# Shorter key ranges, and row sums spread by two rounded matmuls instead of one fp32 matmul

## The chip, the cores and the metric

The kernel runs on all 8 cores of one Trainium2 chip. Each core computes its own rows of the output, and the cores do not talk to each other. The metric is the device time in microseconds of the slowest core.

## The reference

The model has two layers over 1024 tokens of width 256. Layer 0 is the part that matters here: `s * silu(g)`, where `s` is a causal attention with normalised heads ("a" below) and `g` a block with a second causal attention ("b") and eight experts. Both attentions have 16 heads of 128 that share 4 key and value heads.

```python
scores = jnp.einsum('bhqd,bhkd->bhqk', q, k) / jnp.sqrt(jnp.float32(D))
causal = jnp.triu(jnp.ones((s, s), dtype=bool), k=1)
scores = jnp.where(causal, -jnp.inf, scores)
weights = jax.nn.softmax(scores, axis=-1)
attn = jnp.einsum('bhqk,bhkd->bhqd', weights, v)
...
return jnp.einsum('bsd,od->bso', attn, w_o)
```

A query needs no key behind its own position. In layer 1 a token sees 64 tokens back and the first 32. So each core computes 212 query rows of layer 0: the 32 front rows, and 180 body rows that begin 116 rows after those of the core before it.

## The kernel before

The same program runs on every core, with other rows and masks. Layer 0's attentions run first (`layer0_attentions`), then its experts, then layer 1.

**Groups and tiles.** There are 8 groups: 4 key heads of attention "b", then 4 of attention "a". Each group has 7 query tiles, in the order 0, 1, 2, 3, front, 4, 5. A body tile is 30 query rows times 4 heads, so 120 rows; the front tile is 32 times 4, so 128 rows against 128 keys. Every body tile is computed against all 1024 keys (8 blocks of 128), and the mask hides what a query must not see. `ORDER`, `LAG` and the tables `PRODUCT`, `ROPE`, `TURN`, `SPLIT` and `STAT` fix by hand what each engine does in step s, one step per tile; s runs over 56 tiles, with a lead and a tail. Below, "step 0" to "step 6" is s modulo 7. All matrix products but a few run as three matmuls of rounded halves (`split3`, L61).

**One tile.** In step s TensorE computes the scores of tile s into the one score bank `psS` (`score`, L699); it may start when the masked maximum of tile s-1 has been taken (`negmax`). VectorE adds the mask, writes the result to `pr` and takes the row maximum in one operation (`masked`, L1004). ScalarE takes the exponential and the row sum `rs` (`power`, L853). Two steps later TensorE transposes the block (`turn`, L714), in batches of four blocks to a bank; ScalarE writes the rounded high half (`high`), VectorE the rest (`low`).

**Parts.** Two body tiles make a part, and the front tile belongs to the third part of its group. Two steps after a part's last tile, that is in steps 3, 5 and 1, VectorE takes the reciprocals of the row sums (`reciprocals`, L1022) and GpSimd writes them on a diagonal (`diagonal`, L1150). One step later, in steps 4, 6 and 2, TensorE multiplies the probabilities with the values (`values`, L725), 8 blocks, and then the diagonal with a matrix of ones, which puts each reciprocal on all partitions (L743 and L744). ScalarE copies that out (`sums`), and VectorE multiplies it in (`scaled`).

**What stands beside it.** The same steps compute the heads of a later group: products on TensorE (`multiply`, steps 0, 1, 3, 4, 5 and 6), copies on ScalarE, for attention "a" also statistics and normalisation (`statistics`, `head_rstd`, `mean`, `normalise`), then `rope` on VectorE and `add` on GpSimd (steps 1, 3, 4 and 5), and the transposes of the heads at the end of TensorE's steps 2, 4, 5 and 6 (`turn_heads`, L689). In step 4 TensorE also projects the group before (`project`, L747). All engines work their instructions in the order written. VectorE's order in a step is: `heads_low`, `add_out`, `mean`, `scaled`, `rope`, `reciprocals`, `masked`, `low`, `statistics`. GpSimd's is: `diagonal`, `head_rstd`, `add`, then splits of weights and values. The queue of SyncE only issues loads.

## Time and profile before

| | us |
|---|---|
| median of 3 runs | 634.53 (632.3 to 664.2) |
| the profiled execution | 633.29 |
| its span, slowest core | 631.5 (all cores 624.8 to 631.5) |
| TensorE busy | 546.0 (86%) |
| VectorE busy | 371.3 (59%) |
| ScalarE busy | 310.7 (49%) |
| GpSimd busy | 245.7 (39%) |

The profile shows the slowest core of one execution. A busy time is the union of an engine's instructions. Durations of matmuls are modelled and overlap, so the price of a matmul in a row of matmuls is the distance between two starts. A bracket behind an instruction gives the idle time of its engine just before it, and what ended it. "PEclk" is the granted TensorE clock, 1.00 for 2.4 GHz and 0.50 for 1.2.

### The profile page before, as it was taken

The page shows a single profiled execution, that of the slowest core. Times are in us where ns is not written, and L with a number is a line of the kernel's source. Part 1 is how long each engine was busy: PE and PEld are TensorE (multiplying, and loading weights), DVE is VectorE, ACT ScalarE, POOL GpSimd, SP SyncE. Part 2 cuts the span into 40 slices and gives each one's busy share as a digit, 9 for nine tenths or more (in the row PEclk, how much of TensorE's full clock was granted, in tenths as well). Part 3 has the DMA queues.
Part 4 walks back from the last instruction along what each step waited for, and adds up shares of the span by engine and source line. Part 5 has one row for each costly group of instructions (what it writes and reads, how often), then busy time and mean ns, then how long its engine had stood idle before and what let it go on. Part 6 is the DMA issues. An engine that isn't in the chain of part 4 may idle for free. (4 is left out here: it accounts for less than half of the span.)

```text
span 631.5 us, 9948 instructions; the slowest of 8 cores (624.8 to 631.5 us)
## 1 busy us (share of the span) xinstructions
PE 546.0 (86%) x3300; PEld 471.5 (75%) x3300; DVE 371.3 (59%) x1015; ACT 310.7 (49%) x771; POOL 245.7 (39%) x301
## 2 busy tenths in 40 slices
PE   1767899999989889898889859999999859789994
PEld 0665788988879778796778749999999824567772
DVE  4674678566776767867766426655555445245541
ACT  2645577574785776765745404444344201224451
POOL 1123557344485584754641101322323214212330
PEclk9968799999999999999899988999999979559998
DMA  7560100200202002010010118965555072000000
GB/s 196 99 170 18 34 1 2 85 1 19 66 2 84 2 1 85 1 34 1 2 33 1 34 56 290 324 204 183 173 194 166 14 205 80 2 1 1 0 2 14
DMA packets 21921, 45.44 MB, mean 72 GB/s; under 512 B 2423, under 2 KB 14079, under 8 KB 21871
## 3 DMA queue, kind: packets, MB, share of 16 engines
q1 hardware_dynamic: 21871, 44.81, 23.1%
q8 instruction: 27, 0.44, 0.3%
q14 instruction: 23, 0.19, 0.1%
HBM read 44.59 MB, written 0.22 MB: 71 GB/s over the span
## 5 line engine op out<-in xcount | busy, mean ns | idle before, releaser
L1613 PE MATMUL e_psU<-e_xt,e_w_raw 128*128 128x212 f32 x448 | 91.4, 350 | 0.0
L1613 PEld LDWEIGHTS e_psU<-e_xt,e_w_raw 128*128 128x128 f32 x448 | 79.9, 195 | 0.3
L858 ACT ACTIVATE l_pr<-l_pr,l_nm 120x1024 f32<-120x1024 f32 (+1 forms) x56 | 58.5, 1045 | 40.2 <-DVE l_nm L1013 40.1
L866 ACT ACTIVATE l_pth<-l_psP 128x480 fp32r<-128x480 f32 (+1 forms) x104 | 51.5, 543 | 41.0 <-PE l_psP L722 40.4
L1782 POOL TENSOR_TENSOR e_gl<-e_gf,e_gh 128x212 fp32r<-128x212 f32 x56 | 35.9, 642 | 90.5 <-ACT e_gh L1671 90.5
L1019 DVE TENSOR_TENSOR l_ptl<-l_psP,l_pth 128x480 fp32r<-128x480 f32 (+1 forms) x104 | 60.7, 621 | 9.4 <-ACT l_pth L866 9.2
L63 PE MATMUL l_psS<-l_kh,l_qh 128*120 128x512 f32 (+1 forms) x104 | 45.4, 437 | 23.1 <-DVE l_nm L1013 23.1
L1013 DVE CUSTOM_DVE_ANT_0 l_pr<-l_psS,g_mask 120x1024 f32<-120x1024 f32 x48 | 58.2, 1212 | 5.3 <-PE l_psS L65 5.1
L63 PE MATMUL l_psJ<-l_wh,l_xh 128*128 128x256 f32 (+2 forms) x148 | 51.2, 346 | 7.9 <-ACT l_vraw L826 6.8
L63 PE MATMUL l_psO<-l_pth,l_vh 128*128 128x240 f32 (+1 forms) x192 | 56.0, 292 | 1.9 <-DVE l_ptl L1019 1.9
L65 PE MATMUL l_psO<-l_pth,l_vl 128*128 128x240 f32 (+1 forms) x192 | 53.8, 280 | 0.0
L64 PE MATMUL l_psO<-l_ptl,l_vh 128*128 128x240 f32 (+1 forms) x192 | 53.7, 280 | 0.0
L1665 ACT ACTIVATE e_th<-e_psU 128x212 f32<-128x212 f32 x56 | 19.4, 347 | 68.6 <-PE e_psU L1613 68.6
L722 PE MATMUL l_psP<-g_ident,l_pr 120*128 120x120 f32 x392 | 50.4, 270 | 0.0
L1161 POOL TENSOR_SCALAR l_diag<-g_ident,l_rr 120x120 f32<-120x120 f32 x48 | 27.5, 584 | 58.6 <-DVE l_rr L1028 58.6
L1705 DVE SCALAR_TENSOR_TENSOR e_th<-e_th,e_psU 128x212 f32<-128x212 f32 x56 | 20.9, 374 | 49.6 <-ACT e_th L1665 49.5
L722 PEld LDWEIGHTS l_psP<-g_ident,l_pr 120*128 120x128 f32 x392 | 44.8, 143 | 6.1 <-issue 0.2
L65 PE MATMUL l_psJ<-l_wh,l_xl 128*128 128x256 f32 (+2 forms) x148 | 46.7, 316 | 0.0
L64 PE MATMUL l_psJ<-l_wl,l_xh 128*128 128x256 f32 (+2 forms) x148 | 46.5, 314 | 0.0
L1534 POOL TENSOR_SCALAR l_pr<-l_pr,l_rr 120x212 f32<-120x212 f32 (+1 forms) x28 | 21.8, 777 | 54.6 <-DVE l_rr L1464 54.5
L63 PEld LDWEIGHTS l_psS<-l_kh,l_qh 128*120 128x120 f32 (+1 forms) x104 | 19.4, 187 | 30.1 <-issue 26.7
L64 PE MATMUL l_psS<-l_kl,l_qh 128*120 128x512 f32 (+1 forms) x104 | 41.0, 394 | 0.0
(231 smaller groups left out, 1416.7 us busy)
## 6 DMA issues: line engine op xcount, KB each, us to landing
e_w_raw<-in_w_experts SPq DMA_DIRECT2D x28, 768.0 KB, 4.3
kvc_w_raw<-in_w_experts SPq DMA_DIRECT2D x4, 768.0 KB, 11.8
c_raw<-in_w_qkv_c SPq DMA_DIRECT2D x5, 512.0 KB, 7.1
l_wraw<-in_w_qkv_b SPq DMA_DIRECT2D x4, 512.0 KB, 6.8
l_woraw<-in_w_o_b SPq DMA_DIRECT2D x4, 512.0 KB, 3.8
l_wraw<-in_w_qkv_a SPq DMA_DIRECT2D x4, 512.0 KB, 5.1
l_woraw<-in_w_o_a SPq DMA_DIRECT2D x4, 512.0 KB, 3.6
l_pr<-in_x SPq DMA_DIRECT2D x2, 512.0 KB, 3.6
```

The source lines that it names most:

```text
L63: pe.matmul(out, wh, xh, start=start, stop=False)
L64: pe.matmul(out, wh, xl, start=False, stop=False)
L65: return pe.matmul(out, wl, xh, start=False, stop=stop)
L722: mm = pe.transpose(psP[f % NPB][:, j * r:(j + 1) * r], pr[0:r, s % NPR, y * P:(y + 1) * P], G["ident"][0:r, 0:r])
L858: act.activation(x, x, ACT.Exp, scale=-1.0, bias=nm[0:r, c:c + 1], accum_out=rs[0:r, s:s + 1]).then_inc(probs, 1)
L866: act.activation(split_probs(pth, s, b), bank_of(s, b), ACT.Copy).then_inc(pt_hi, 1)
L1013: dve.tensor_tensor_reduce(out=pr[0:r, s % NPR, 0:n], in0=psS[0:r, 0:n], in1=m, scale=-1.0, scalar=BIG, op0=ALU.add, op1=ALU.min, accum_ou ...
L1019: dve.tensor_tensor(split_probs(ptl, s, b), bank_of(s, b), split_probs(pth, s, b).bitcast(F32), ALU.subtract).then_inc(pt_lo, 1)
L1161: x = pool.tensor_scalar(diag[0:ROWS, c:c + ROWS], G["ident"][0:ROWS, 0:ROWS], rr[0:ROWS, f:f + 1], None, ALU.mult)
L1534: pool.tensor_scalar(x, x, rr[0:r, s:s + 1], None, ALU.mult).then_inc(shares, 1)
L1613: mm = pe.matmul(psU[n % NU][:, j * NS:(j + 1) * NS], W.raw[:, i % W.ring, c:c + P], xt[:, k, :], start=k == 0, stop=k == KT - 1)
L1782: pool.tensor_tensor(gl[:, n % G4, :], gf[:, n % G4, :], gh[:, n % G4, :].bitcast(F32), ALU.subtract).then_inc(g_lo, 1)
```

## The change

Body tiles are computed against fewer keys. With 1024 tokens and 30 rows per tile, the last core's tiles 0 to 5 need 874, 904, 934, 964, 994 and 1024 keys. `keys_of` gives 896, 904, 964, 964, 1024 and 1024, for all cores. The scores, the mask and the exponential take that many columns; tile 0 loses its eighth block. The transposes of a cut block write fewer rows, and its products with the values contract over fewer. In the first part the eighth block's products cover tile 1 alone, and the eighth block is now multiplied before the seventh.

The reciprocals go onto two diagonals, a rounded high part and the rounded rest. VectorE copies the reciprocal with rounding and subtracts, with a drain between; GpSimd writes both diagonals for a whole part in one operation of 2 x 2 x 120 columns (and one of 2 x 128 for the front tile). TensorE multiplies them with rounded ones in two accumulating matmuls that cover the front too. All 128 partitions take part, so the row sums are set to one at the start.

```diff
+    def keys_of(s):
+        if is_front(s):
+            return P
+        x = tiles[s][1]
+        return (NT - 1) * P if needed(x) <= (NT - 1) * P else needed(x // PT * PT + PT - 1)
     def batches_of(s):
-        return [[0]] if is_front(s) else [list(range(b, b + 4)) for b in range(0, NT, 4)]
+        blocks = -(-keys_of(s) // P)
+        return [[0]] if is_front(s) else [list(range(b, min(b + 4, blocks))) for b in range(0, blocks, 4)]
...
-                for k in range(0, 256 if is_front(s) else T, 512):
-                    e = min(256 if is_front(s) else T, k + 512)
+                n = 256 if is_front(s) else keys_of(s)
+                for k in range(0, n, 512):
+                    e = min(n, k + 512)
...
-                        mm = pe.transpose(psP[f % NPB][:, j * r:(j + 1) * r], pr[0:r, s % NPR, y * P:(y + 1) * P], G["ident"][0:r, 0:r])
+                        n = block_rows(s, y)
+                        mm = pe.transpose(psP[f % NPB][0:n, j * r:(j + 1) * r], pr[0:r, s % NPR, y * P:y * P + n], G["ident"][0:r, 0:r])
...
-                for y in range(NT):
-                    lo = 0 if with_front(q) and y == 0 else FROWS
-                    c = 0 if lo == 0 else main(y)
+                for y in (*range(NT - 2), NT - 1, NT - 2):
+                    skip = sum(keys_of(s - PT + 1 + j) <= y * P for j in range(PT)) * ROWS
+                    lo = 0 if with_front(q) and y == 0 else FROWS + skip
+                    c = 0 if lo == 0 else main(y) + skip
+                    n = block_rows(s, y)
...
-                if with_front(q):
-                    pe.matmul(psP[f % NPB][:, 0:FROWS], G["ones"][0:FROWS, :], diag[0:FROWS, 0:FROWS], start=True, stop=True)
-                pe.matmul(psP[f % NPB][:, FROWS:COLS], G["ones"][0:ROWS, :], diag[0:ROWS, FROWS:COLS], start=True,
-                          stop=True).then_inc(filled, 1)
+                lo = 0 if with_front(q) else FROWS
+                for part in range(2):
+                    mm = pe.matmul(psP[f % NPB][:, lo:COLS], ones[:], diag[:, part, lo:COLS], start=part == 0, stop=part == 1)
+                mm.then_inc(filled, 1)
...
-                if with_front(q):
-                    f = s - PT
-                    dve.reciprocal(rr[0:FROWS, f:f + 1], rs[0:FROWS, f:f + 1])
-                dve.reciprocal(rr[0:ROWS, s - PT + 1:s + 1], rs[0:ROWS, s - PT + 1:s + 1]).then_inc(recip, 1)
+                t = slice(s - PT if with_front(q) else s - PT + 1, s + 1)
+                dve.reciprocal(rr[:, t], rs[:, t])
+                dve.drain()
+                dve.tensor_copy(rparts[:, t, 0], rr[:, t])
+                dve.drain()
+                dve.tensor_tensor(rparts[:, t, 1], rr[:, t], rparts[:, t, 0].bitcast(F32), ALU.subtract).then_inc(recip, 1)
...
-            dve.memset(G["ones"][:], 1.0)
+            dve.memset(rs[:], 1.0).then_inc(cleared, 1)
             dve.memset(G["logits"][:], 0.0)
             dve.memset(mv[:], 0.0)
+            dve.memset(G["ones"][:], 1.0)
             dve.drain()
+            dve.tensor_copy(ones[:], G["ones"][:]).then_inc(cleared, 1)
...
-                for j in range(PT):
-                    c, f = FROWS + j * ROWS, s - PT + 1 + j
-                    x = pool.tensor_scalar(diag[0:ROWS, c:c + ROWS], G["ident"][0:ROWS, 0:ROWS], rr[0:ROWS, f:f + 1], None, ALU.mult)
-                x.then_inc(diag_s, 1)
+                pool.tensor_tensor(diag[:, :, FROWS:COLS].rearrange("p c (t n) -> p c t n", t=PT), eye(PT, ROWS),
+                                   wide(slice(s - PT + 1, s + 1), PT, ROWS), ALU.mult).then_inc(diag_s, 1)
```

## Rows read from the trace of the kernel before

**Rows 1.** Stretches: length; PE, PEld, DVE, ACT, POOL busy; PEclk, DMA share, GB/s.
```profile
71.00:310.00 239.00, 221.81 (x1538) 196.33 (x1538) 170.08 (x447) 162.32 (x362) 139.37 (x167) 1.00 0.08 25
310.00:313.40 3.40, 3.40 (x18) 3.40 (x17) 1.88 (x7) 3.40 (x9) 1.68 (x3) 0.50 0.01 2
```

**Rows 2.** Waits, 55 to 370 us: total us, times, longest.
```profile
PE l_psS L63 <- DVE l_nm L1013: 23.1, 18, 3.9
```

**Rows 3.** Timeline of VectorE, steps 5 and 1: start us, us, operation.
```profile
198.55 0.15 DVE L1028 RECIPROCAL l_rr<-l_rs 120x2 f32<-120x2 f32 x1
198.62 1.20 DVE L1013 CUSTOM_DVE_ANT_0 l_pr<-l_psS,g_mask 120x1024 f32<-120x1024 f32 x1
199.75 0.08 DVE L1013 DVE_READ_ACCUMULATOR2_ANT l_nm<- 120x1 f32 x1
...
214.15 0.16 DVE L1027 RECIPROCAL l_rr<-l_rs 128x1 f32<-128x1 f32 x1
...
214.28 1.20 DVE L1013 CUSTOM_DVE_ANT_0 l_pr<-l_psS,g_mask 120x1024 f32<-120x1024 f32 x1
```

**Rows 4.** Timeline of TensorE: first scores of steps, transposes of step 2.
```profile
199.98 0.47 PE L63 MATMUL l_psS<-l_kh,l_qh 128*120 128x512 f32 x1
...
215.64 0.46 PE L63 MATMUL l_psS<-l_kh,l_qh 128*120 128x512 f32 x1 [1.53 <-DVE l_nm L1013]
...
221.97 0.66 PE L696 MATMUL l_psP<-g_ident,l_m 128*128 128x128 f32 x4 [0.38 <-POOL l_m L1136]
...
227.51 0.36 PE L63 MATMUL l_psS<-l_kh,l_qh 128*128 128x256 f32 x1 [1.24 <-DVE l_nm L1013]
...
297.46 0.46 PE L63 MATMUL l_psS<-l_kh,l_qh 128*120 128x512 f32 x1 [2.68 <-DVE l_nm L1013]
...
309.10 0.36 PE L63 MATMUL l_psS<-l_kh,l_qh 128*128 128x256 f32 x1 [2.44 <-DVE l_nm L1013]
```

**Rows 5.** Timeline of TensorE: prices of transposes, value products and row sums.
```profile
197.39 0.98 PE L722 MATMUL l_psP<-g_ident,l_pr 120*128 120x120 f32 x8
...
336.61 0.33 PE L65 MATMUL l_psO<-l_pth,l_vl 128*128 128x368 f32 x1
336.77 0.28 PE L63 MATMUL l_psO<-l_pth,l_vh 128*128 128x240 f32 x1
336.89 0.27 PE L64 MATMUL l_psO<-l_ptl,l_vh 128*128 128x240 f32 x1
...
346.67 0.57 PE L744 MATMUL l_psP<-l_diag,g_ones 120*128 120x240 f32 x2
347.08 3.62 PE L755 MATMUL l_psP<-l_woraw,l_o 128*122 128x256 f32 x16
```

**Rows 6.** Line 1013, the mask: count; ns least/median/most; first, last start.
```profile
L1013 DVE CUSTOM_DVE_ANT_0 l_pr<-l_psS,g_mask x48: 1199/1212/1225, 54.5 to 355.1; 120x1024 f32<-120x1024 f32 x48
L1013 DVE CUSTOM_DVE_ANT_0 l_pr<-l_psS,g_front x8: 279/282/287, 73.8 to 343.6; 128x128 f32<-128x128 f32 x8
```

**Rows 7.** The chain of waits: two tiny operations, a drain between.
```profile
558.29 0.17 DVE l_g L350
...
558.53 0.17 DVE l_val L352
```

**Rows 8.** Timeline of GpSimd: the diagonals of step 5, and a two-operand operation.
```profile
198.80 1.14 POOL L1161 TENSOR_SCALAR l_diag<-g_ident,l_rr 120x120 f32<-120x120 f32 x2 [2.81 <-DVE l_rr L1028]
...
206.21 1.27 POOL L1140 TENSOR_TENSOR l_wl<-l_wraw,l_wh 128x512 fp32r<-128x512 f32 x1
```

**Rows 9.** Timeline of VectorE, the start of the program.
```profile
4.38 1.40 DVE L909 BATCH_NORM_STATS2 l_st<-l_pr 128x6 f32<-128x256 f32 x4 [3.31 <-DMA l_pr<-in_x]
```

**Rows 10.** Timeline of VectorE, step 1 of the last group.
```profile
332.61 1.23 DVE L1013 CUSTOM_DVE_ANT_0 l_pr<-l_psS,g_mask 120x1024 f32<-120x1024 f32 x1 [0.54 <-PE l_psS L65]
```

**Rows 11.** Timeline of VectorE: the same split of weights at two places.
```profile
61.37 3.35 DVE L945 SCALAR_TENSOR_TENSOR l_wl<-l_wraw,l_lnw,l_wh 128x512 fp32r<-128x512 f32 x2 [2.54 <-ACT l_wh L791]
...
98.61 1.48 DVE L945 SCALAR_TENSOR_TENSOR l_wl<-l_wraw,l_lnw,l_wh 128x512 fp32r<-128x512 f32 x2 [1.41 <-ACT l_wh L791]
```

More of the change, by code:

```diff
@@ L447, in with_front, with needed, block_rows @@
         return q % NPART == NPART - 1
+    def needed(x):
+        return T - (QT - 1 - x) * QB
+    def keys_of(s):
[3 more added lines that the diff above has]
+        return (NT - 1) * P if needed(x) <= (NT - 1) * P else needed(x // PT * PT + PT - 1)
     def batches_of(s):
-        return [[0]] if is_front(s) else [list(range(b, b + 4)) for b in range(0, NT, 4)]
+        blocks = -(-keys_of(s) // P)
+        return [[0]] if is_front(s) else [list(range(b, min(b + 4, blocks))) for b in range(0, blocks, 4)]
+    def block_rows(s, y):
+        return min(P, keys_of(s) - y * P)
     def main(y):
@@ L484, in layer0_attentions @@
         nm, rs, rr = S.sb("nm", [P, 2 * NPR]), S.sb("rs", [P, S_]), S.sb("rr", [P, S_])
-        diag, rsum = S.sb("diag", [P, COLS]), S.sb("rsum", [P, COLS])
+        diag, rsum = S.sb("diag", [P, 2, COLS], F32R), S.sb("rsum", [P, COLS])
+        rparts, ones = S.sb("rparts", [P, S_, 2], F32R), S.sb("ones", [P, P], F32R)
         o, woraw = S.sb("o", [P, REP, NS]), S.sb("woraw", [P, REP, HID])
@@ L731, in values @@
                     pe.wait_ge(o_out, q)
-                for y in range(NT):
-                    lo = 0 if with_front(q) and y == 0 else FROWS
-                    c = 0 if lo == 0 else main(y)
-                    ph, pl = (x[:, q % 2, c:c + COLS - lo] for x in (pth, ptl))
-                    mm = split3(pe, psO[:, lo:COLS], vh[:, u, y, :], vl[:, u, y, :], ph, pl, y == 0, y == NT - 1)
+                for y in (*range(NT - 2), NT - 1, NT - 2):
[3 more added lines that the diff above has]
+                    n = block_rows(s, y)
+                    ph, pl = (x[0:n, q % 2, c:c + COLS - lo] for x in (pth, ptl))
+                    mm = split3(pe, psO[:, lo:COLS], vh[0:n, u, y, :], vl[0:n, u, y, :], ph, pl, y == 0, y == NT - 2)
                 mm.then_inc(pv, 1)
@@ L853, in power @@
             def power(s):
-                r, n = rows_of(s), P if is_front(s) else T
+                r, n = rows_of(s), keys_of(s)
                 act.wait_ge(negmax, s + 1)
@@ L857, in power @@
                 c = s % (2 * NPR)
+                if s == 0:
+                    act.wait_ge(cleared, 1)
                 act.activation(x, x, ACT.Exp, scale=-1.0, bias=nm[0:r, c:c + 1], accum_out=rs[0:r, s:s + 1]).then_inc(probs, 1)
@@ L1004, in masked @@
             def masked(s):
-                r, n = rows_of(s), P if is_front(s) else T
+                r, n = rows_of(s), keys_of(s)
                 dve.wait_ge(scores, s + 1)
@@ L1010, in masked @@
                 j = 0 if is_front(s) else (QT - 1 - tiles[s][1]) * QB
-                m = G["front0"][0:r, 0:n] if is_front(s) else G["mask0"][:, j:j + T]
+                m = G["front0"][0:r, 0:n] if is_front(s) else G["mask0"][:, j:j + n]
                 c = s % (2 * NPR)
@@ L1152, in diagonal @@
                 s = last_of[q]
+                if q == 0:
+                    pool.wait_ge(ident_in, 16)
                 pool.wait_ge(recip, q + 1)
```

10 lines of the change are left out of this document (7 added, 3 removed).

## The prediction

> **What bounds the kernel now.** The chain that ended last covers only the last layer, so I read the stage that the change touches, the layer-0 attention (about 55 to 370 us), by the table of stretches first: TensorE is busy 221.81 of 239.00 us at full clock [rows 1]. That looks like a TensorE bound. The list of waits then says who holds it: score matmuls waited 23.1 us, 18 times, for VectorE's masked maximum [rows 2]. The third view, the timelines, shows where. A group is seven tiles, steps 0 to 6. VectorE runs `reciprocals` in steps 1, 3 and 5, between `rope` and `masked`, and the next score (steps 2, 4, 6) starts when that mask is done: TensorE idles 1.53 us before step 2 and 1.24 us before step 4, and in step 6 it starts 0.15 us after the maximum is read (199.75 + 0.08, then 199.98), with no room [rows 3, 4]. In groups whose steps also prepare normalised heads, the transposes at the end of step 2 wait for a GpSimd sum (0.38 us) [rows 4], which itself hangs on VectorE's step 1. So in these groups the chain leaves TensorE from the mask of step 5 to the mask of step 3; only from the score of step 4 to the projection at its end does TensorE set the pace.
>
> **The change, part by part.**
> *Scores and transposes.* Tiles 0 to 3 of a group lose 128, 120, 60 and 60 of 1024 keys. The 368-column matmul is followed after 0.16 us, a 240-column one after 0.12 [rows 5]: 0.43 ns a column. Three matmuls each give 0.17, 0.15, 0.08 and 0.08 us in steps 0 to 3. One transpose of 48 goes, in step 2: eight take 0.98 us with one latency in it, so 0.10. The other cut blocks still stream 120 rows, so they give nothing.
> *Values.* In step 4 block 7 of the first part streams 120 instead of 240 columns. No row has 120; per matmul between 0 and 0.12 us, and I take the column price, 0.05, so 0.15 for three. The order of blocks 6 and 7 moves no wait.
> *Row sums.* The fp32 matmul of 240 columns takes 0.41 us (346.67 to 347.08) [rows 5]; with the front's 128 columns, by the same price, 0.63. Two rounded ones take 2 x 0.12 or 2 x 0.16. Saved: 0.17 in steps 4 and 6, 0.31 in step 2.
> TensorE in all: step 0 0.17, step 1 0.15, step 2 0.49, step 3 0.08, step 4 0.32, step 6 0.17, so 1.38 us a group and 11.0 in eight.
> *Masks.* 1212 ns for 1024 columns, 282 for 128 [rows 6], so 1.04 ns a column: 0.13, 0.12, 0.06, 0.06 us less in steps 0 to 3. The exponentials shrink too, but the transposes that need them come two steps later; nothing.
> *Reciprocals.* Today the mask starts 0.07 us after the reciprocal, or 0.13 with the front's second one [rows 3]. After, a reciprocal, a drained copy and a drained subtraction come before it. Tiny operations with a drain between start 0.24 us apart [rows 7]; so 0.24 + 0.24 + 0.07 = 0.55, which is 0.47 more in steps 3 and 5 and 0.42 in step 1. Bounds: 0.15 more if the two only issue (0.07 each), 0.70 if each also pays its neighbour's end. I take 0.47, since those rows are of this size and kind.
> *Diagonals.* One GpSimd operation of 480 columns replaces two of 120 (1.14 us) [rows 8]. A two-operand one of 512 took 1.27 [rows 8], so about 1.2, or 1.9 with the front. The upper bound is the scalar form's 4.8 ns a column, 2.3 and 3.5 us. GpSimd waits 2.81 us for the reciprocal in step 5 and TensorE reads the diagonal a step later; nothing, or 0.4 us in step 1 of four groups at the upper bound, 1.7 us.
> *Start.* The memset of the row sums and the rounded copy of the ones end while VectorE waits 3.31 us for the first x [rows 9]; nothing. The two new semaphore waits come long after.
>
> **The sum.** In the four groups with head statistics, step 4 gives 0.32; step 1 costs 0.42 - 0.12 = 0.30, step 3 0.47 - 0.06 = 0.41, step 5 0.47. Net +0.86, times four +3.4 us: here what TensorE saves in steps 6 to 3 only lengthens its waits. In the two groups before them TensorE paces steps 6 to 3: 1.3 gained (1.0 where the mask of step 1 catches up), 0.41 and 0.47 lost, together -0.6. In the first group the waits are on score and mask themselves: 0.17 + 0.13 + 0.15 + 0.12 for tiles 0 and 1, 0.06 and 0.08 for the next, 0.32 in step 4, about -1.0. In the last group VectorE idles after its step 1 reciprocals (0.54 us) [rows 10], so they are free: 0.57 for tiles 0 and 1, 0.49 and 0.32 gained; against it 0.41 and 0.47 in steps 3 and 5, of which the same idling takes a part (I keep 0.5 together), and 0.1 in the tail, where 0.42 meets 0.31. That is -0.8. Sum +1.0 us.
>
> **The clock.** The waits grow: before step 2 from 1.53 to 1.53 + 0.30 + 0.32 = 2.15, before step 4 from 1.24 to 1.24 + 0.41 + 0.08 = 1.73. A wait of 2.44 us stood before a stretch at half clock, 310.0 to 313.4 us, 3.4 us with TensorE busy throughout, so 1.7 us lost; the waits of 2.68 before 297.46 and of 1.53 stand inside 239 us at full clock [rows 1, 4]. So a wait of that size goes either way, and no row shows what follows one of 1.73 or 2.15. Of the eight in the four groups I take two as hit on the slowest core, one before step 4 (1.7) and one before step 2, where 0.38 + 0.49 us of waiting for GpSimd hides part (0.8): +2.5. The Trainium skill (TensorE: Matmul & The Clock Gate, "The HAM clock gate") puts an idle array back to half clock and says that its watch runs free of the kernel. By that rule equal waits may differ, as the two of 2.68 and 2.44 us do; if no wait were hit, the sum would be 634.3.
>
> The profiled execution took 633.29 us (span 631.5 and 1.8 around it), 1.2 below the median of 634.53. 633.3 + 1.0 + 2.5 = **636.8 us**, no change that can be told.
>
> **Rivals.**
> *TensorE paces after all* (chance 0.12). If the two added operations hide, all 11.0 us come: 622, at best, to 628. For it, the 93% busy share; against it, the idle gaps before steps 2 and 4, which are VectorE's.
> *Half clock at every lengthened wait* (0.14, slower). It decides as soon as most of the eight lengthened waits before steps 2 and 4 of the four groups are followed by a stretch like that at 310 us: 8 x 1.7 - 4 x 0.87 = 10.1, so 633.3 + 1.0 + 10.1 = 644.4; stretches in other groups would carry it past 646. For it, the half clock after the 2.44 us; against it, the full clock after the 2.68 us.
> *VectorE stands behind GpSimd* (0.06). Two equal scalar_tensor_tensor operations on VectorE took 3.35 us at one place and 1.48 at another [rows 11], so something held them. If the added copy and subtraction meet a GpSimd operation of 1.27 us, half of it at the twelve places of the four groups is 7.6 us: 643. Against it: GpSimd waits for the reciprocal at that moment [rows 8]. The Trainium skill (SBUF — State Buffer, "Who interferes with whom") has the two engines share a port pair under an exclusive lock; by that rule the subtraction, with two SBUF inputs, is such an operation.
> *The rounded matmuls don't do it* (0.02): if columns under 256 streamed like fp32, the sums would cost 0.4 more in each of the eight groups, 640. Against it: 240 columns in 0.12 us.
>
> **The numbers.** The forecast has 0.66. Its own bounds: low, 0.32 less at some 18 paced places (-5.8) and no further half clock, 628.5; high, 0.23 more there (+4.1), the slow diagonal (+1.7) and two more hits (+3.4), 646. The range 628 to 646 leaves out most of the first rival and the end of the second. 2% is 12.7 us, about what a measurement here can tell from no change: below 620.6 nothing reaches (0.01), above 646 the end of the second and third rival and of the bounds (0.07), between 0.92.
>
> **What would show it.** After the change: the fp32 row-sum matmuls gone and two of 0.12 or 0.16 us in their place; masks of about 1.08 us (896 columns) and 1.15 (964); 0.55 us from reciprocal to mask in steps 1, 3 and 5; TensorE's total wait for the mask up from 23.1 to some 32 us although it works 11 us less; stage end within 4 us of before. Wrong would be a wait total that falls, many new stretches at half clock, or VectorE operations of over 0.3 us between reciprocal and mask.

## The result, and the profile after

| | before | after |
|---|---|---|
| median of the runs | 633.16 us (10 runs) | 649.07 us (9 runs) |
| the profiled execution | 633.29 us | 645.42 us |
| its span, slowest core | 631.5 us | 643.4 us |
| layer-0 attention, all cores | 322.2 to 325.3 us | 328.8 to 334.7 us |
| last of the experts' products to the end | 131.9 to 133.0 us | 133.3 to 136.5 us |
| half clock in the layer-0 attention, slowest core | 3.4 us | 17.1 us |

The changed kernel is slower: 1.0244 times the time before, 95% interval 1.0216 to 1.0273. The forecast was 636.8 in a range of 628 to 646; it missed. "Layer-0 attention" is here and below the time from the first score to the first product of the experts (into `psU`), read from TensorE's timeline; the last row begins at the start of the last of these products. Half clock is counted in stretches that begin between 70 and 360 us.

The list of waits, 55 to 370 us, after (who waited, for whom: us, times, longest), answers [rows 2]:

```profile
PE l_psS L63 <- DVE l_nm L1038: 31.5, 23, 3.4
```

From 23.1 us and 18 times to 31.5 and 23: VectorE's mask holds the next score for longer. Where it comes from shows in the timeline of VectorE, steps 5 and 3, after; it answers the first rows of [rows 3]:

```profile
198.90 0.16 DVE L1051 RECIPROCAL l_rr<-l_rs 128x2 f32<-128x2 f32 x1
199.13 0.17 DVE L1053 CAST l_rparts<-l_rr 128x2 fp32r<-128x2 f32 x1
199.70 0.16 DVE L1055 TENSOR_TENSOR l_rparts<-l_rr,l_rparts 128x2 fp32r<-128x2 f32 x1 [0.40 <-issue]
199.85 1.22 DVE L1038 CUSTOM_DVE_ANT_0 l_pr<-l_psS,g_mask 120x1024 f32<-120x1024 f32 x1
...
227.45 0.16 DVE L1051 RECIPROCAL l_rr<-l_rs 128x2 f32<-128x2 f32 x1
227.68 0.17 DVE L1053 CAST l_rparts<-l_rr 128x2 fp32r<-128x2 f32 x1
227.92 0.16 DVE L1055 TENSOR_TENSOR l_rparts<-l_rr,l_rparts 128x2 fp32r<-128x2 f32 x1
228.07 1.16 DVE L1038 CUSTOM_DVE_ANT_0 l_pr<-l_psS,g_mask 120x964 f32<-120x964 f32 x1
```

From reciprocal to mask it is 0.62 us (227.45 to 228.07), where 0.07 stood before, and 0.95 at 198.90, since the difference there waited 0.40 us for nothing that the profile shows. The mask of 964 columns takes 1.16 us. TensorE's timeline of one group after, scores that waited and the row sums of step 4, answers [rows 4]:

```profile
217.01 0.47 PE L63 MATMUL l_psS<-l_kh,l_qh 128*120 128x512 f32 x1 [1.89 <-DVE l_nm L1038]
...
229.39 0.35 PE L63 MATMUL l_psS<-l_kh,l_qh 128*128 128x256 f32 x1 [1.82 <-DVE l_nm L1038]
...
235.32 0.39 PE L767 MATMUL l_psP<-l_diag,l_ones 128*128 128x240 f32 x2
...
261.16 0.46 PE L63 MATMUL l_psS<-l_kh,l_qh 128*120 128x512 f32 x1 [1.89 <-DVE l_nm L1038]
```

The waits are 1.89 and 1.82 us, before 1.53 and 1.24. A group takes 44.15 us (217.01 to 261.16); before, two groups took 81.82 us (215.64 to 297.46 in [rows 4]), so 40.91 each. The table of stretches after (columns as in [rows 1]) shows what the waits bring on:

```profile
71.00:185.00 114.00, 104.11 (x729) 92.88 (x729) 79.52 (x197) 72.22 (x166) 60.88 (x71) 1.00 0.08 24
185.40:188.80 3.40, 3.40 (x18) 3.38 (x17) 1.88 (x5) 3.40 (x9) 1.80 (x2) 0.50 0.00 0
188.80:229.80 41.00, 35.50 (x242) 30.98 (x241) 28.09 (x89) 24.75 (x57) 23.97 (x25) 1.00 0.12 33
229.80:233.20 3.40, 3.40 (x19) 3.38 (x18) 1.92 (x5) 3.40 (x9) 1.86 (x2) 0.51 0.00 0
```

Before, TensorE had full clock from 71 to 310 us. Now a stretch at half clock begins at 185.4 and at 229.8, half a microsecond behind the score of step 4, at 274.1 again, and then at 304.8 and 318.5.

### The profile page after: what moved, and what is told of

The parts are those of the page before. It is cut to its first block and busy times, and to the rows that moved or that the text cites. A ratio compares the mean times of both kernels' runs of the same rounds, so it can differ in the third digit from the quotient of the medians.

```text
span 643.4 us, 9968 instructions; the slowest of 8 cores (635.5 to 643.4 us)
## 1 busy us (share of the span) xinstructions
PE 546.0 (85%) x3276; PEld 471.6 (73%) x3276; DVE 374.4 (58%) x1057; ACT 306.5 (48%) x771; POOL 242.4 (38%) x277
## 5 line engine op out<-in xcount | busy, mean ns | idle before, releaser
L883 ACT ACTIVATE l_pr<-l_pr,l_nm 120x964 f32<-120x964 f32 (+4 forms) x56 | 56.1, 1001 | 50.9 <-DVE l_nm L1038 50.7
L63 PE MATMUL l_psS<-l_kh,l_qh 128*120 128x512 f32 (+4 forms) x104 | 44.4, 427 | 31.6 <-DVE l_nm L1038 31.5
L891 ACT ACTIVATE l_pth<-l_psP 128x480 fp32r<-128x480 f32 (+2 forms) x104 | 50.7, 536 | 39.0 <-PE l_psP L741 38.7
L1044 DVE TENSOR_TENSOR l_ptl<-l_psP,l_pth 128x480 fp32r<-128x480 f32 (+2 forms) x104 | 59.8, 613 | 10.9 <-ACT l_pth L891 10.8
L63 PE MATMUL l_psO<-l_pth,l_vh 128*128 128x240 f32 (+1 forms) x192 | 58.6, 305 | 2.4 <-DVE l_ptl L1044 2.4
L1038 DVE CUSTOM_DVE_ANT_0 l_pr<-l_psS,g_mask 120x964 f32<-120x964 f32 (+3 forms) x48 | 55.5, 1156 | 4.0 <-PE l_psS L65 4.0
L741 PE MATMUL l_psP<-g_ident,l_pr 120*128 120x120 f32 (+3 forms) x384 | 52.1, 279 | 0.0
L1192 POOL TENSOR_TENSOR l_diag<-g_ident,l_rparts 128x480 fp32r<-128x480 f32 x24 | 23.7, 989 | 69.5 <-DVE l_rparts L1055 69.5
L741 PEld LDWEIGHTS l_psP<-g_ident,l_pr 120*128 120x128 f32 (+3 forms) x384 | 45.2, 146 | 3.7 <-issue 0.2
L63 PEld LDWEIGHTS l_psO<-l_pth,l_vh 128*128 128x128 f32 x192 | 38.4, 200 | 4.9 <-DVE l_ptl L1044 2.6
```

What stands on the lines that cost most here:

```text
L63: pe.matmul(out, wh, xh, start=start, stop=False)
L741: mm = pe.transpose(psP[f % NPB][0:n, j * r:(j + 1) * r], pr[0:r, s % NPR, y * P:y * P + n], G["ident"][0:r, 0:r])
L883: act.activation(x, x, ACT.Exp, scale=-1.0, bias=nm[0:r, c:c + 1], accum_out=rs[0:r, s:s + 1]).then_inc(probs, 1)
L891: act.activation(split_probs(pth, s, b), bank_of(s, b), ACT.Copy).then_inc(pt_hi, 1)
L1038: dve.tensor_tensor_reduce(out=pr[0:r, s % NPR, 0:n], in0=psS[0:r, 0:n], in1=m, scale=-1.0, scalar=BIG, op0=ALU.add, op1=ALU.min, accum_ou ...
L1044: dve.tensor_tensor(split_probs(ptl, s, b), bank_of(s, b), split_probs(pth, s, b).bitcast(F32), ALU.subtract).then_inc(pt_lo, 1)
```

## The experiments

Times are medians, ratios are to the kernel before on the same chip; layer 0, half clock and the last part are as in the table above, over the eight cores of the profiled execution. e14_poolfirst, e15_poolfirst2 and e16_keys2 ran on chips on which the kernel before took 646 and 658 us; they stand in the text below.

| kernel | us | ratio | layer 0, us | half clock, us | last part, us |
|---|---|---|---|---|---|
| the change | 649.07 | 1.0244 | 328.8 to 334.7 | 17.1 to 13.7 | 133.3 to 136.5 |
| e1_keys | 629.78 | 0.9958 | 319.2 to 322.1 | 6.8 to 3.4 | 132.6 to 133.1 |
| e2_sums | 649.68 | 1.0264 | 336.2 to 337.6 | 17.1 to 13.7 | 133.3 to 136.4 |
| e3_fill | 641.00 | 1.0134 | 327.5 to 329.2 | 0 | 132.4 to 136.5 |
| e4_early | 641.30 | 1.0133 | 326.2 to 328.5 | 10.2 | 132.2 to 136.6 |
| e5_split | 647.86 | 1.0228 | 336.5 to 339.2 | 17.1 to 10.2 | 132.2 to 133.4 |
| e6_pad | 645.58 | 1.0210 | 329.2 to 337.8 | 23.9 to 10.2 | 132.3 to 133.1 |
| e7_placed | 640.47 | 1.0108 | 327.6 to 330.0 | 13.7 to 10.2 | 133.1 to 135.3 |
| e8_keysfill | 629.95 | 0.9959 | 318.3 to 321.2 | 3.4 to 0 | 132.1 to 133.1 |
| e9_fillpad | 639.14 | 1.0115 | 327.6 to 328.4 | 0 | 132.8 to 133.2 |
| e10_keysfull | 630.72 | 0.9975 | 318.1 to 321.0 | 3.4 to 0 | 133.2 to 133.5 |
| e11_hybrid | 640.14 | 1.0133 | 328.4 to 330.1 | 3.4 | 132.7 to 135.4 |
| e12_order | 658.21 | 1.0389 | 343.0 to 345.6 | 27.3 to 17.1 | 132.1 to 133.2 |
| e13_poolsplit | 655.90 | 1.0345 | 341.1 to 347.3 | 37.5 to 27.3 | 133.0 to 135.3 |
| e17_rows68 | 626.59 | 0.9906 | 315.0 to 317.6 | 6.8 to 3.4 | 132.3 to 133.3 |

**Which part.** The two halves of the change by themselves, and then the VectorE operations alone.

e1_keys, against the change (diagonals, `ones` and the two semaphore waits go back in the same way):

```diff
-                for part in range(2):
-                    mm = pe.matmul(psP[f % NPB][:, lo:COLS], ones[:], diag[:, part, lo:COLS], start=part == 0, stop=part == 1)
-                mm.then_inc(filled, 1)
+                if with_front(q):
+                    pe.matmul(psP[f % NPB][:, 0:FROWS], G["ones"][0:FROWS, :], diag[0:FROWS, 0:FROWS], start=True, stop=True)
+                pe.matmul(psP[f % NPB][:, FROWS:COLS], G["ones"][0:ROWS, :], diag[0:ROWS, FROWS:COLS], start=True,
+                          stop=True).then_inc(filled, 1)
...
-                dve.drain()
-                dve.tensor_copy(rparts[:, t, 0], rr[:, t])
-                dve.drain()
-                dve.tensor_tensor(rparts[:, t, 1], rr[:, t], rparts[:, t, 0].bitcast(F32), ALU.subtract).then_inc(recip, 1)
```

> Only the shorter key ranges; reciprocals, diagonals and row sums are those of the kernel before. Theory (the split of the reciprocals on VectorE does the harm, by lengthening its chain and by bringing on half clock): about 629 us (626 to 632), since masks, scores and value products only get shorter, with the waits before steps 2 and 4 near 1.3 and 1.4 us and no more half-clock stretches in layer 0 than the one or two of before. Rival (the shorter scores alone lengthen TensorE's waits enough to bring on half clock): several new half-clock stretches between 150 and 300 us, and 636 us or more.

e2_sums, against the change:

```diff
     def keys_of(s):
-        if is_front(s):
-            return P
-        x = tiles[s][1]
-        return (NT - 1) * P if needed(x) <= (NT - 1) * P else needed(x // PT * PT + PT - 1)
+        return P if is_front(s) else T
...
-                for y in (*range(NT - 2), NT - 1, NT - 2):
+                for y in range(NT):
...
```

> Only the new row sums (reciprocal, rounded copy and difference on VectorE, two rounded matmuls); all body tiles keep 1024 keys. Theory: all of the loss is here, three added stretches of 0.55 us per group on VectorE's chain (about 5 us over the stage) and the half clock that they bring on: 645 to 652 us, with half-clock stretches of 3.4 us in most groups between 150 and 300 us. Rival (both parts are needed to bring on half clock, the shorter scores by making TensorE early): at most the one or two stretches of before, and 638 to 641 us from the chain alone.

e5_split, against e1_keys:

```diff
-                dve.reciprocal(rr[0:ROWS, s - PT + 1:s + 1], rs[0:ROWS, s - PT + 1:s + 1]).then_inc(recip, 1)
+                dve.reciprocal(rr[0:ROWS, s - PT + 1:s + 1], rs[0:ROWS, s - PT + 1:s + 1])
+                t = slice(s - PT + 1, s + 1)
+                dve.drain()
+                dve.tensor_copy(rparts[0:ROWS, t, 0], rr[0:ROWS, t])
+                dve.drain()
+                dve.tensor_tensor(rparts[0:ROWS, t, 1], rr[0:ROWS, t], rparts[0:ROWS, t, 0].bitcast(F32), ALU.subtract).then_inc(recip, 1)
```

> The shorter key ranges with the old diagonals and fp32 row sums, and on VectorE alone the rounded copy and the difference behind the reciprocal, with their drains; nothing reads their results, GpSimd only waits for them. Theory (VectorE's chain and the half clock it brings on are the whole loss): layer 0 at 333 to 335 us on the slowest core with three to five half-clock stretches, in all 643 to 649 us. Rival (the wide diagonal on GpSimd and the rounded matmuls have a share): near the 629.8 us of the shorter keys alone, at most 636 us.

The shorter keys alone are faster than before, 629.78 us, interval 0.9942 to 0.9974. The row sums alone give 649.68, as slow as the whole change. And on top of the shorter keys the copy, the difference and their drains, whose results nothing reads, take 18.1 us (629.78 to 647.86; 17 by the ratios). So what VectorE does between reciprocal and mask, 24 times two tiny operations, is enough for a loss of this size. It is not the change's own loss piece by piece: layer 0 is longer in e5_split than in the change (336.5 to 339.2 us against 328.8 to 334.7), and the last part shorter.

**What the time is made of.** e3_fill keeps TensorE busy in its waits, without a touch on VectorE's code:

```diff
+                if s % TILES in (2, 4) and 21 < s < 48:
+                    pe.wait_ge(o_out, sum(e + LAG + 1 < s for e in ends))
+                    for _ in range(10 if s > 43 else 6):
+                        pe.matmul(psO[:, COLS:COLS + P], G["ident"][:], G["ident"][:], start=True, stop=True)
                 if s == 0:
                     pe.wait_ge(copied, 6)
                 else:
                     pe.wait_ge(negmax, s)
```

> The changed kernel, with idle matmuls (identity by identity, 128 columns in fp32, into unused columns; 6 of them, 10 in the group of 305 us) put into TensorE's waits before the scores of steps 2 and 4 in the four groups with head statistics. They take nothing off VectorE's chain. Theory clock: the half-clock stretches between 150 and 330 us go, the slowest core's layer 0 falls from 334.6 to about 327, and the time from 649 to about 641. Rival (the chain alone makes the loss, half clock only comes with it): 648 to 650 us as without them, whatever the granted clock shows.

TensorE's timeline of e3_fill, the same scores as above, and the table of stretches from 71 to 330 us of the change and of e3_fill, in this order:

```profile
216.10 0.49 PE L63 MATMUL l_psS<-l_kh,l_qh 128*120 128x512 f32 x1 [0.47 <-DVE l_nm L1042]
...
228.49 0.38 PE L63 MATMUL l_psS<-l_kh,l_qh 128*128 128x256 f32 x1 [0.39 <-DVE l_nm L1042]
...
258.57 0.50 PE L63 MATMUL l_psS<-l_kh,l_qh 128*120 128x512 f32 x1 [0.46 <-DVE l_nm L1042]
```

```profile
71.00:330.00 259.00, 231.35 (x1546) 205.20 (x1546) 175.83 (x484) 160.86 (x367) 142.41 (x154) 0.97 0.08 24
```

```profile
71.00:330.00 259.00, 241.91 (x1698) 215.05 (x1697) 180.88 (x496) 163.62 (x374) 146.16 (x157) 1.00 0.08 26
```

VectorE's mask still releases the scores, but the array never rests for long, the clock stays at 1.00, and a group takes 42.47 us (216.10 to 258.57) instead of 44.15. So a stretch at half clock costs 1.68 us, and they cost 8.1 us in all (649.07 to 641.00; 7.0 by the ratios). Four of the eight cores get one at 361 to 368 us instead, past the stretch that the table counts. Without half clock a group still takes 42.47 us instead of 40.91.

e6_pad adds nine drains where VectorE waits for the input:

```diff
+            for _ in range(9):
+                dve.drain()
             dve.wait_ge(x_in[0], 16)
             x_statistics(0)
```

> The changed kernel with 9 drains added on VectorE at the start of the program, where it waits 3.3 us for the input. Observed so far: VectorE pauses about 0.4 us at its instructions number 188, 444 and 1211 (in the kernel before at 443 and 827), numbers that differ by multiples of 128; 1211 is the last rotation before layer 1, and there most cores then take 136.4 us after the experts, not 133. Theory pause: with every instruction 9 later the pause falls on one that waits 3.8 us for TensorE anyway; the wait before layer 1 is 2.98 us again, not 3.34, all cores take 133 us after the experts, and the time falls to 645 to 647 us. Rival (layer 1 is longer because of what layer 0's new half-clock stretches leave behind): 649 us, and 136 us on most cores.

VectorE's last rotation ahead of layer 1, in the change and then in e6_pad:

```profile
547.80 1.22 DVE L263 TENSOR_TENSOR pc_m<-pc_psJ,c_tq 90x1024 f32<-90x1024 f32 x1 [2.05 <-issue]
```

```profile
546.68 1.22 DVE L263 TENSOR_TENSOR pc_m<-pc_psJ,c_tq 90x1024 f32<-90x1024 f32 x1 [1.70 <-PE pc_psJ L194]
```

In the change the operation waits 0.35 us longer, at the end for nothing that the profile shows ("issue"): this is the pause. With nine more instructions ahead of it the pause is gone from there, and all cores need 132.3 to 133.1 us for the last part, where seven of eight had needed 135.2 to 136.5. The median falls by 3.5 us, by the ratios 2.2, with intervals that overlap (1.0169 to 1.0251 against 1.0216 to 1.0273). Layer 0 keeps its stretches at half clock, so the longer layer 1 did not come from them. e9_fillpad has both edits:

> The changed kernel with both remedies at once, the idle matmuls in TensorE's waits (8.1 us when tried alone) and the 9 drains that move VectorE's pause (3.5 us alone). What is left over the shorter keys alone should be the longer chain through VectorE by itself. Theory (three separate terms that add up): 637.5 us, with no half clock between 70 and 330 us and 133 us after the experts on all cores. Rival (the two remedies act on the same loss): 640 to 641 us.

It took 639.14 where 637.5 was asked: 1.9 us below e3_fill, 1.2 by the ratios, again with intervals that overlap. So the place of the pause is shown; its price is not, beyond a difference of 1 to 3.5 us between these medians. The pause is not all of it either. In e3_fill all eight cores have it (2.05 us before the same operation), and five of them need only 132.4 to 133.4 us. What parts the cores is the clock in layer 1, here of the change, core 0 (133.3 us) and then core 3 (136.5 us), columns as in [rows 1]:

```profile
545.40:572.70 27.30, 21.47 (x61) 14.67 (x61) 8.89 (x59) 5.58 (x19) 6.04 (x6) 0.50 0.00 1
```

```profile
544.10:564.60 20.50, 16.80 (x50) 11.90 (x50) 4.72 (x24) 4.50 (x16) 5.30 (x5) 0.50 0.01 2
564.60:568.00 3.40, 1.03 (x6) 0.55 (x4) 2.87 (x29) 0.51 (x3) 0.04 (x1) 1.00 0.00 0
568.00:578.20 10.20, 9.49 (x22) 6.92 (x23) 3.16 (x12) 1.34 (x5) 1.62 (x2) 0.50 0.00 0
```

Core 3 comes to full clock for 3.4 us and then falls back for another 10.2. Which cores get such a second stretch was not settled. In e5_split, with six VectorE instructions more than the change, the operation does not pause either, and all cores need 132.2 to 133.4 us; but in e7_placed, without the pause, two cores still need 135.3. So that the longer layer 1 comes from the pause is likely, not shown.

649.07 less 8.1 (half clock) less 1.9 (the drains) is 639.1. The 9.4 us from there to the shorter keys alone (629.78; 9.9 by the ratios) are what is left, and are put down to the chain through VectorE: layer 0 takes 327.6 to 328.4 us in e9_fillpad and 319.2 to 322.1 with the shorter keys alone.

**Where else VectorE could do it.** Three kernels move reciprocal, copy and difference off the stretch ahead of the mask.

e4_early:

```diff
-                if s - LAG in ends:
-                    reciprocals(ends[s - LAG])
                 if 0 <= s < S_ and s % TILES not in MASK_FIRST:
                     masked(s)
+                if s - LAG + 1 in ends:
+                    reciprocals(ends[s - LAG + 1])
```

> The changed kernel, with reciprocal, rounded copy and difference moved on VectorE to one step earlier, right behind the mask of steps 0, 2 and 4, where VectorE later waits anyway. Theory (the wait between reciprocal and mask is what costs): mask starts without a reciprocal ahead of it, waits before steps 2 and 4 fall to about 1.3 us, no new half clock; 626 to 631 us, faster than before. Rival (the cost lies elsewhere: GpSimd's wide diagonal, or the rounded sums on TensorE): 640 us or more remains.

e7_placed, with the drains of e6_pad too:

```diff
             for s in range(FIRST, END):
+                if s % TILES == 3 and s - LAG in ends:
+                    reciprocals(ends[s - LAG])
                 for i, r in at(SPLIT, s):
                     heads_low(i, r)
...
-                if s - LAG in ends:
-                    reciprocals(ends[s - LAG])
                 if 0 <= s < S_ and s % TILES not in MASK_FIRST:
                     masked(s)
+                if s % TILES != 2 and s - LAG + 1 in ends:
+                    reciprocals(ends[s - LAG + 1])
```

> The changed kernel with the 9 drains, and with reciprocal, copy and difference moved to three places: behind the mask of steps 0 and 4, and first in step 3 (not behind the mask of step 2, where they delay the head statistics and with them the rope and mask of step 3). Theory (the chain through VectorE alone decides): waits before steps 2 and 4 at 1.2 to 1.4 us, one or two half-clock stretches in layer 0 as before, layer 0 at 320 to 323 us, in all 627 to 630 us. Rival (another cost of the new row sums remains): 634 us or more.

e11_hybrid, with the drains and idle matmuls as in e3_fill (6 before the scores s = 25, 32 and 39, 8 before 44 and 46):

```diff
-                if s - LAG in ends:
+                if s % TILES == 3 and s - LAG in ends:
                     reciprocals(ends[s - LAG])
                 if 0 <= s < S_ and s % TILES not in MASK_FIRST:
                     masked(s)
+                if s % TILES != 2 and s - LAG + 1 in ends:
+                    reciprocals(ends[s - LAG + 1])
```

> The changed kernel with the 9 drains; reciprocal, copy and difference sit behind the mask of steps 0 and 4, and in step 3 stay where the change has them, right ahead of the mask, where GpSimd waits for them (first in step 3 the copy stood 1.76 us behind a GpSimd operation). Idle matmuls fill the waits before step 4 of the four groups with head statistics and before step 2 of the last of them. Theory (one lengthened stretch per group remains of three, and no half clock): a group at 41.5 us, 630 to 633 us in all. Rival (VectorE meets GpSimd in steps 0 and 4 too): 636 us or more.

All three stay near 640 us. A reason stands in two timelines of e7_placed, VectorE and GpSimd:

```profile
223.03 1.76 DVE L1053 CAST l_rparts<-l_rr 128x2 fp32r<-128x2 f32 x1
```

```profile
222.38 2.39 POOL L1173 TENSOR_TENSOR l_wl<-l_wraw,l_wh 128x1024 fp32r<-128x1024 f32 x1
```

and in those of e11_hybrid:

```profile
231.63 1.03 DVE L1058 CAST l_rparts<-l_rr 128x2 fp32r<-128x2 f32 x1
232.74 1.27 DVE L1060 TENSOR_TENSOR l_rparts<-l_rr,l_rparts 128x2 fp32r<-128x2 f32 x1
```

```profile
231.35 1.29 POOL L1172 TENSOR_TENSOR l_m<-l_m 122x512 f32<-122x512 f32 x1 [1.64 <-DVE l_m L1023]
232.72 1.27 POOL L1174 TENSOR_TENSOR l_m<-l_m,l_tqa 122x512 f32<-122x512 f32 x1
```

A copy of two columns, 0.17 us in the change, stands 1.76 us and ends at 224.79, 0.02 us behind the end of GpSimd's operation (224.77); in e11_hybrid the copy ends 0.02 us behind one GpSimd operation and the difference 0.02 us behind the next. The Trainium skill (SBUF — State Buffer, "Who interferes with whom") says that the two engines share a port pair under an exclusive lock, and that a copy or cast in a two-port mode, or an operation with two SBUF inputs, blocks behind a GpSimd one that holds it. The trace agrees, with the 1.76 and 1.27 us; in which mode the copy ran no view shows. In the change the same copy took 0.168 to 0.171 us at all 24 places, and at 20 of them GpSimd sat idle, waiting for the difference: the place on the critical chain was the quiet one. In e4_early a second effect is in it: behind the mask of step 2 the operations delay the head statistics, and the wait before step 4 grew to 2.6 us.

**Without VectorE.** e13_poolsplit gives the split to GpSimd and puts its diagonals behind the additions; e12_order is e1_keys with that order.

```diff
-                dve.reciprocal(rr[:, t], rs[:, t])
-                dve.drain()
-                dve.tensor_copy(rparts[:, t, 0], rr[:, t])
-                dve.drain()
-                dve.tensor_tensor(rparts[:, t, 1], rr[:, t], rparts[:, t, 0].bitcast(F32), ALU.subtract).then_inc(recip, 1)
+                dve.reciprocal(rr[:, t], rs[:, t]).then_inc(recip, 1)
...
+                pool.tensor_copy(rparts[:, t, 0], rr[:, t]).then_inc(split, 1)
+                pool.wait_ge(split, 2 * q + 1)
+                pool.tensor_tensor(rparts[:, t, 1], rr[:, t], rparts[:, t, 0].bitcast(F32), ALU.subtract).then_inc(split, 1)
+                pool.wait_ge(split, 2 * q + 2)
...
-                if s - LAG in ends:
-                    diagonal(ends[s - LAG])
                 for i, r in at(STAT, s):
                     if i >= HKV:
                         head_rstd(i, r)
                 for i, r in at(ROPE, s):
                     if i:
                         add(i, r)
+                if s - LAG in ends:
+                    diagonal(ends[s - LAG])
```

> The shorter key ranges alone, and on GpSimd the diagonal written behind the step's additions instead of ahead of them (TensorE needs it a step later, the additions at once, for the transposes of steps 2, 4 and 5). Theory (the diagonal delays those transposes, as the waits of 0.4 to 0.9 us for GpSimd before the transposes of step 2 say): a group with head statistics at 40.5 us or less instead of 41.0, and 627 to 628.5 us. Rival (the additions wait for VectorE anyway): 629.8 us, as the shorter keys alone.

> The changed kernel, but the rounded copy and the difference are made by GpSimd (two operations on 2 or 3 columns, right ahead of its wide diagonal), which writes its diagonals behind the step's additions; VectorE keeps one reciprocal and no drain. The rounded matmuls and the shorter keys stay. Theory (only the VectorE operations between rope and mask harm; the rounded sums themselves cost nothing and save 0.17 us in the steps where TensorE paces): no new half clock between 150 and 290 us, 626 to 629 us. Rival (the rounded sums can't be had for nothing, since GpSimd's added operations hold up its additions or meet VectorE's): 632 us or more.

Both theories on the order fell, by 27 us and more. In e13_poolsplit the list of those who waited for the split (us, times) names TensorE:

```profile
who waited for it (us, times):
  PE l_psP L767: 25.9, 8
```

GpSimd's head statistics wait for the end of VectorE's step, and a diagonal behind them comes too late for the row sums of the next. So e14_poolfirst is e13_poolsplit without the last part of that diff: the split on GpSimd, the old order.

> As e13_poolsplit (copy and difference on GpSimd, one reciprocal on VectorE, rounded row sums, shorter keys), with GpSimd's order as in the kernel before: diagonal ahead of the head statistics, not behind the additions, where it had to sit out the statistics of its own step. GpSimd then takes about 1.5 us for a part (0.55 for the split, 0.99 for the diagonal) where it took 1.15. Theory (only the VectorE operations between rope and mask harm): 627 to 631 us, waits before steps 2 and 4 near 1.3 us, no new half clock between 150 and 290 us. Rival (the rounded sums cost wherever the split is): 636 us or more.

On the chip of that run the kernel before took 646.45 us. In the experts, which the change does not touch, the granted clock was 0.81 for long stretches (385 to 400 us on core 1, for one) and not half, so the total of 643.03 is not compared. Layer 0 took 317.0 to 320.2 us, with no half clock between 150 and 285 us. GpSimd's timeline, step 5, shows the price:

```profile
235.86 0.18 POOL L1184 CAST l_rparts<-l_rr 128x2 fp32r<-128x2 f32 x1 [2.55 <-DVE l_rr L1051]
236.12 0.19 POOL L1186 TENSOR_TENSOR l_rparts<-l_rr,l_rparts 128x2 fp32r<-128x2 f32 x1
236.39 0.99 POOL L1193 TENSOR_TENSOR l_diag<-g_ident,l_rparts 128x480 fp32r<-128x480 f32 x1
```

The split takes 0.53 us there (235.86 to 236.39), and GpSimd had waited 2.55 us. The same kernel and that of e1_keys, both on one other chip:

> The kernel of e14_poolfirst once more, since on the chip of that run the kernel before took 646 us, not 633, with half clock in the experts on most cores. Its layer 0 already read 317 to 320 us there, against 322 to 325 before, 319 to 322 with the shorter keys alone and 329 to 335 after the change. Theory (the loss is in the VectorE operations alone): 626 to 629 us, below the shorter keys alone. Rival: no better than those, 630 us or more.

> The shorter key ranges alone (the kernel of e1_keys) on the same chip as e15_poolfirst2, so that the two differ only in the new row sums with their split on GpSimd. Theory: 629 to 630 us, 1 to 3 us above the other. Rival: the same time within half a microsecond.

There the kernel before took 657.54 us, 653.95 and 653.36 were measured, and the granted clock in the experts was 0.81 on the slowest cores, so only the ratios count: 0.9942 (0.9919 to 0.9964) with the new row sums, 0.9941 (0.9914 to 0.9968) without. Once VectorE is rid of the split, the rounded row sums neither cost nor give anything that the total shows; layer 0 is some 1.5 us shorter with them (317.7 to 320.2 us against 319.2 to 322.2).

**The value products.** In every kernel with the shorter keys, step 4 is longer than forecast. TensorE's timeline of e1_keys, the eighth block of the first part between its neighbours:

```profile
228.75 0.27 PE L65 MATMUL l_psO<-l_pth,l_vl 128*128 128x240 f32 x1
228.94 0.32 PE L63 MATMUL l_psO<-l_pth,l_vh 8*128 8x120 f32 x1
229.11 0.27 PE L64 MATMUL l_psO<-l_ptl,l_vh 8*128 8x120 f32 x1
229.22 0.27 PE L65 MATMUL l_psO<-l_pth,l_vl 8*128 8x120 f32 x1
229.42 0.38 PE L63 MATMUL l_psO<-l_pth,l_vh 128*128 128x240 f32 x1
229.63 0.28 PE L64 MATMUL l_psO<-l_ptl,l_vh 128*128 128x240 f32 x1
```

Matmuls of 240 columns follow each other after 0.11 us. Into the three of 8 rows it takes 0.19, to the second of them 0.17, out of them 0.20 and to the next full one 0.21. So half the columns cost 0.3 us more, not 0.15 less. The Trainium skill (TensorEngine Tiling (Array Packing), "Key Properties") says that a change of the tiling mode drains TensorE. The trace shows 0.06 to 0.10 us more at each of four places, which fits; that 8 rows bring on such a change it does not show. e17_rows68, against e14_poolfirst:

```diff
-        return (NT - 1) * P if needed(x) <= (NT - 1) * P else needed(x // PT * PT + PT - 1)
+        return (NT - 1) * P if needed(x) <= (NT - 1) * P else max(needed(x // PT * PT + PT - 1), (NT - 1) * P + 68)
```

> The kernel of e14_poolfirst with 964 keys for tile 1 instead of 904, so that the eighth block of the first part contracts over 68 rows, not 8. In the runs so far the three matmuls of 8 rows and 120 columns and the change to them and back stood 0.67 us where three of 240 columns stood 0.34, in step 4, the one step in which TensorE sets the pace; those of 68 rows in step 6 stood 0.34. Theory (8 rows are what costs): the value products of step 4 at 2.8 us again instead of 3.1, a group with head statistics at about 40.5 us instead of 40.8, so 2 to 2.5 us less over layer 0 than that kernel: 315 to 318 us there. Rival (the 0.3 us come from the order of the blocks or the 120 columns): 40.8 us a group and layer 0 at 317 to 320 us as before.

```profile
221.80 0.35 PE L63 MATMUL l_psS<-l_kh,l_qh 128*128 128x256 f32 x1 [1.26 <-DVE l_nm L1038]
...
225.10 0.22 PE L63 MATMUL l_psO<-l_pth,l_vh 68*128 68x120 f32 x1
225.15 0.27 PE L64 MATMUL l_psO<-l_ptl,l_vh 68*128 68x120 f32 x1
225.26 0.28 PE L65 MATMUL l_psO<-l_pth,l_vl 68*128 68x120 f32 x1
...
225.77 0.39 PE L767 MATMUL l_psP<-l_diag,l_ones 128*128 128x240 f32 x2
```

With 68 rows the second matmul follows after 0.05 us, and from the score to the row sums step 4 takes 3.97 us (221.80 to 225.77); in e14_poolfirst it is 4.29 (core 1), in e1_keys 4.28, and in the change it is not comparable, since half clock falls into it. The order of the blocks and the 120 columns are those of e14_poolfirst, so the rows cost. Layer 0 fell to 315.0 to 317.6, and the whole to 626.59 us, 0.9906 of the time before (0.9884 to 0.9927): more computed keys, and the lowest ratio of all kernels here, below both the kernel before and the change. Its interval overlaps that of e15_poolfirst2, so what the 68 rows give in the total is not shown.

**More for the clock.** e8_keysfill puts 8 idle matmuls into each of the two long waits of e1_keys (s = 44 and 46). e10_keysfull adds some at s = 48, 50, 51, 53 and 55, and in the stage ahead of layer 1:

```diff
+                for _ in range({len(ropes) - 2: 4, len(ropes) - 1: 12}.get(u, 0)):
+                    pe.matmul(psX[0][:, 0:P], G["ident"][:], G["ident"][:], start=True, stop=True)
                 pe.wait_ge(summed, u + 1)
```

> The shorter key ranges alone, with 8 idle fp32 matmuls in each of the two long waits of the last group with head statistics (before its steps 2 and 4, about 2.8 us). Theory clock: the one half-clock stretch near 300 us goes, 1.7 us less than the 629.8 us of the shorter keys alone: 628 us. Rival (the half-clock stretch lies in the chain's shadow): 629.8 us.

> The shorter key ranges alone, with idle fp32 matmuls in the long waits of the last two groups (8 before the scores at 296 and 308 us, 4 before that at 322 us, 2 before four later ones) and in the two last waits ahead of layer 1 (4 and 12, before the transposes that wait for GpSimd). Theory clock: no half clock in layer 0, and the half-clock stretch of 27 us at the head of layer 1, in which TensorE is busy for 20 us, mostly gone: 620 to 625 us. Rival (those stretches lie in the shadow of GpSimd's and VectorE's chains): 628 to 630 us.

Both theories fell. In e8_keysfill the stretch near 300 us went on all cores, but five of eight got one near 354 us instead, at the tail of layer 0, and the median stayed. For e10_keysfull, the table of stretches at the head of layer 1 (columns as before), first of e8_keysfill, then of e10_keysfull:

```profile
531.00:559.00 28.00, 20.57 (x72) 14.35 (x70) 10.70 (x57) 7.03 (x23) 6.98 (x6) 0.56 0.00 1
```

```profile
531.00:559.00 28.00, 22.42 (x108) 17.16 (x107) 11.19 (x61) 7.50 (x25) 8.24 (x7) 0.76 0.00 0
```

The clock rose from 0.56 to 0.76 there, and the last part took 133.2 to 133.5 us instead of 132.1 to 133.1. A faster array fell to half clock a little later and ended no sooner, as this half clock lies in the shadow of other engines; which ones was not tried.

## Right and wrong, step by step

- **Who bounds the kernel**: right. The waits for the mask grew to 31.5 us where "some 32" was said, and the two operations did not hide; the first rival (TensorE paces after all) fell. That the total came so near is in part luck: the single waits are 1.89 and 1.82 us where 2.15 and 1.73 were forecast.
- **The split on VectorE**: right kind, a little small. 0.55 us was worked out from tiny operations 0.24 apart; it is 0.62, since the gaps are 0.23 and 0.24 as taken, but the last step, to the mask, is 0.15 where 0.07 was taken. Three places a group make 0.2 us more.
- **Masks, row sums, diagonals**: right. 1.08 us for 896 columns, 1.16 for 964; two rounded matmuls stand 0.39 us where the fp32 one stood 0.57 [rows 5]; the wide diagonal takes 0.99 us, and 1.60 with the front's 0.61, less than the 1.2 and 1.9 taken, and hides.
- **Values in step 4**: wrong. The term was -0.15 us a group from the column price, with bounds of 0 and 0.12 us a matmul, which held no loss. It measured +0.3, because of 8 rows. This is the one step where TensorE paces, so nearly half a microsecond a group came in full, by this estimate some 3.8 us in eight groups. These 0.48 us and the 0.2 us of the split are the difference between the forecast group (+0.86) and the measured one at full clock (42.47 against 40.91, so +1.56). With no further half clock the sum was to be 634.3; e9_fillpad reads 639.1.
- **The clock**: the step that failed most. Two of eight lengthened waits were taken as hit, 2.5 us; the half clock measured 7 to 8. The price of one was right (1.7 forecast, 1.68 measured). What was wrong is the count: on the profiled core five of the eight were hit, in each group that before step 4, and both in the last of the four groups. The argument was that a wait of 2.68 us had gone unpunished [rows 4], so that 1.8 might as well; but on core 0 of the same execution of the kernel before, a wait of 2.69 us in the same place, up to 295.00, ran into 6.8 us at half clock (294.3 to 301.1). "Many new stretches at half clock" was named as a sign of being wrong, and it came. The rival "half clock at every lengthened wait" had the mechanism and 0.14 of the chance; its 644.4 would have been nearest.
- **Nothing said of layer 1**: a miss. Instructions were counted by their time, not by their number. Ninety more on VectorE moved a pause onto its last operation ahead of layer 1; the drains that moved it away took 1 to 3.5 us off the medians.
- **VectorE behind GpSimd**: rightly held unlikely for this change, by the wait of GpSimd that stood against it; the same mechanism slowed the split in the three kernels that moved it on VectorE (in e4_early a copy took up to 1.58 us). The rival's 643 does not add up: 7.6 us on 633.3 + 1.0 is 641.9.
- **The whole miss**: 649.07 against 636.8 is 12.3 us, of which by the medians the clock is 5.6 (8.1 instead of 2.5), the chain and the values 4.8 (639.1 instead of 634.3) and layer 1 the 1.9 between e3_fill and e9_fillpad.

## What to carry to other kernels

Before an operation is put on an engine, ask what stands behind it there: two operations of 0.2 us ahead of the mask, with their drains, cost 17 us here, and the same two on GpSimd nothing that shows. Where TensorE waits, a longer wait can be paid twice, so a forecast should price half clock behind every wait that it lengthens; a few idle matmuls in the wait tell how much of the loss that is. Cutting a contraction to 8 rows cost more than it saved here, and 68 rows cost nothing, so compare the start distances around a cut matmul with those of its neighbours.

## What the runs showed of the hardware

- VectorE pauses some 0.4 us at its instructions number 188, 444 and 1211 of the change; in the kernel before it pauses 0.16 us at 443 and 0.45 at 827. The numbers differ by multiples of 128, to within one. In e6_pad, with nine instructions more ahead, the pauses stand at 699 (0.44 us) and 827 (0.34), again in that row. What the pause is was not tried.
- Matmuls of 8 rows: 0.06 to 0.10 us extra at four places around a change into and out of them, none at 68 rows (0.11 between those of 240 columns).
- A VectorE copy of two columns stood 1.76 us behind a GpSimd operation in e7_placed, where it takes 0.17 us alone.
- Waits of 1.8 to 1.9 us were followed by half clock in some groups and not in others, and not in the same ones on all cores; a wait of 2.88 us in e7_placed passed without. Which wait is hit was not settled.
